# Routing of the later stages one iteration ahead, and VectorE's tile product behind two quarters of mixer work

## What was changed

- Each piece of the later stages' routing moves one iteration ahead: the choice from iterations 1 and 5 to 0 and 4, the places from 2 and 6 to 1 and 5, the tables from 0, 3 and 7 to 0, 2 and 6. In iteration 0 the second stage's table takes the slots of FIRST_FREE[0] and the third stage's choice those of FIRST_FREE[1].
- The quads over which GpSimd spreads the row scatters follow from LATE_PLACE by the unchanged line of ROW_QUADS, whose entries are (first quad, end) of stages 2, 3 and 4: they were (0, 2), (6, 10), (14, 20) and are (0, 2), (4, 10), (12, 20). The third stage has 40 such scatters and the fourth 32.
- The unrolled part of the loop ends after iteration 6 and no longer after 7.
- In each tile step VectorE does slot 1 (n = 4k + 1) ahead of the tile product. Slot 1 holds routing pieces in the early iterations and, of the mixer's pieces, only z_lo (n = 9).

```diff
--- before.py
+++ after.py
@@ -49,12 +49,14 @@
 
 
     LATE_S = 2
-    LATE_CHOICE, LATE_PLACE, LATE_TABLE = (1, 5), (2, 6), (0, 3, 7)
+    LATE_CHOICE, LATE_PLACE, LATE_TABLE = (0, 4), (1, 5), (0, 2, 6)
     LATE_COUNT = [8 * it for it in LATE_PLACE]
-    LATE_ITERS = 8
+    LATE_ITERS = 7
     LATE_T0 = S * B0[LATE_S]
 
     FREE = (1, 2, 5, 12, 13, 14, 17, 21, 25, 29)
+
+    FIRST_FREE = ((0, 1, 2, 3, 4, 5, 6, 7, 8, 10), (11, 12, 13, 14, 15, 17, 18, 19, 21, 22, 25, 29))
     CHOICE_STEPS, PLACE_STEPS, TABLE_STEPS = 13, 13, 21
     BLANKS = E - 1
     EPS = 1e-5
@@ -1261,11 +1263,16 @@
 
             def late_pieces(it, n):
 
-                if it in LATE_PLACE and n == 3:
+                if it in LATE_PLACE and n == 2:
                     copy_late_counts(LATE_PLACE.index(it) + LATE_S)
-                if n not in FREE:
+                if it == 0 and n in FIRST_FREE[0]:
+                    at_, of = FIRST_FREE[0].index(n), len(FIRST_FREE[0])
+                    for m in range(TABLE_STEPS * at_ // of, TABLE_STEPS * (at_ + 1) // of):
+                        table(1, m)
+                free = FIRST_FREE[1] if it == 0 else FREE
+                if n not in free:
                     return
-                at_, of = FREE.index(n), len(FREE)
+                at_, of = free.index(n), len(free)
                 if it in LATE_CHOICE:
                     for m in range(CHOICE_STEPS * at_ // of, CHOICE_STEPS * (at_ + 1) // of):
                         choose(LATE_CHOICE.index(it) + LATE_S, m)
@@ -1416,6 +1423,7 @@
                 beside(0)
                 if quad:
                     find_row(nxt, slot)
+                beside(1)
                 if not ends or i < TILES:
                     h = silu_h[:, k % 2, :]
                     dve.wait_ge(s_fs, i + 1)
@@ -1424,7 +1432,6 @@
                                     ).then_inc(s_fh, 1)
                 if quad:
                     find_weight(nxt, slot)
-                beside(1)
                 beside(2)
                 beside(3)
```

## The program it belongs to

```python
xn = _layernorm(x)                                  # x: (16, 512, 128)
s = _L0_attn_ref(xn, ...)                           # mixer:
#   z = layernorm(xn)*gamma + beta;  g, v = split(z @ in_w + in_b)
#   v = causal_dwconv7(v) + scan(v, sigmoid(log_decay)) @ mix_w + mix_b
#   s = xn + (sigmoid(g) * v) @ out_w + out_b
# experts:
#   logits = xn @ Wr; top 2 of 8, softmax over the two -> combine
#   h = silu(xn @ Wg[e]) * (xn @ Wu[e]);  eo = h @ Wd[e] / sqrt(12)
#   ffn = sum over the two experts of combine * eo
g = _silu(_L0_ffn_ref(xn, ...))
return x + s * g
```

## The kernel as it stood

| | |
|---|---|
| median of 3 runs | 657.81 us (656.26 to 657.88) |
| the profiled execution's own time | 659.55 us |
| its span in the trace | 657.5 us |
| TensorE busy | 588.2 us, 89% |
| VectorE busy | 514.4 us, 78% |
| ScalarE busy | 402.4 us, 61% |
| GpSimd busy | 384.3 us, 58% |
| mean granted clock of TensorE | 0.971 |
| VectorE's tile product (line 1423) | 142 times, 0.686 us each |

### Profiler output for the unedited kernel

How to read it: one execution, slowest core, us unless ns; L and a number is a source line. 1 busy time by engine, 2 the same in 40 slices (tenths; PEclk the granted TensorE clock), 3 DMA queues, 4 the chain that set the end, 5 groups by cost and what they waited for, 6 DMA issues and landing times.

```text
span 657.5 us, 14324 instructions
## 1 busy us (share of the span) xinstructions
PE 588.2 (89%) x3610; PEld 512.4 (78%) x3611; DVE 514.4 (78%) x1165; ACT 402.4 (61%) x902; POOL 384.3 (58%) x352
## 2 busy tenths in 40 slices
PE   1976999989999993899999999999999999998970
PEld 1976788868888883778888888888888878787860
DVE  7779688878988882679887868788887888988535
ACT  3787477575756561476666667575766666464642
POOL 2476777733678776723676867733334345748660
PEclk9999999999999997799999999999999999899995
DMA  8991321211222211301211212111111422545546
GB/s 195 330 271 48 93 71 51 74 33 35 59 63 68 63 47 40 82 24 39 63 55 58 63 57 59 57 41 33 41 32 36 166 64 67 170 137 170 164 150 191
DMA packets 69048, 58.47 MB, mean 89 GB/s; under 512 B 10400, under 2 KB 59680, under 8 KB 68992
## 3 DMA queue, kind: packets, MB, share of 16 engines
q1 hardware_dynamic: 59840, 38.64, 22.0%
q0 software_dynamic: 9152, 19.13, 9.0%
HBM read 33.48 MB, written 24.26 MB: 88 GB/s over the span
## 4 chain that ended last, share of the span: by engine, by line
PE 51%; DVE 9%; issue 4%; DMA 3%; POOL 3%; ACT 1%; SPq 0%; DVEq 0%; POOLq 0%; ACTq 0%
PE bank L1659 12%; PE bank L1470 9%; PE bank L1472 9%; PE bank L1471 9%; PE bank L1649 6%; PE bank L1588 4%; DVE acc_gates L1286 2%; DVE work L1423 2%; PE bank L1618 1%; DVE vpad L1293 1%; POOL sorted_x L604 1%; DMA sorted_x<-xn,rows 1%; POOL sorted_x L619 1%; DMA dn_w<-y_tok 1%; POOL y_tok L643 1%
## 5 line engine op out<-in xcount | busy, mean ns | idle before, releaser
L643 POOL DMA_INDIRECT y_tok<-work,to_row x142 | 166.3, 1171 | 159.1 <-ACT work L847 134.6
L604 POOL DMA_INDIRECT sorted_x<-xn,rows x128 | 137.1, 1071 | 49.0 <-issue 38.1
L1286 DVE SCALAR_TENSOR_TENSOR acc_gates<-vpad,params,acc_gates 128x512 f32<-128x512 f32 (+1 forms) x192 | 158.4, 825 | 1.1
L1659 PE MATMUL bank<-dn_w,hid_t 128*128 x1136 | 150.5, 275 | 1.0 <-ACT work L847 0.7
L1659 PEld LDWEIGHTS bank<-dn_w,hid_t 128*128 128x128 f32 x1136 | 138.1, 192 | 1.7 <-issue 1.4
L1470 PE MATMUL bank<-gu_w,xhl 128*128 x284 | 126.3, 445 | 6.0 <-ACT work L873 3.7
L880 ACT ACTIVATE hid_t<-bank 128x512 f32<-128x512 f32 x142 | 84.5, 595 | 72.7 <-PE bank L1649 72.2
L1423 DVE TENSOR_TENSOR work<-work,bank 128x512 f32<-128x512 f32 x142 | 97.4, 686 | 30.5 <-PE bank L1472 18.9
L1472 PE MATMUL bank<-gu_w,xhl 128*128 x284 | 113.7, 400 | 0.0
L1471 PE MATMUL bank<-gu_w,xhl 128*128 x284 | 112.4, 396 | 0.0
L1361 DVE TENSOR_TENSOR xhl<-bank,xhl 128x128 fp32r<-128x128 f32 x142 | 40.8, 287 | 75.9 <-ACT xhl L838 75.2
(11 more groups left out here) (164 smaller groups left out, 908.5 us busy)
## 6 DMA issues: line engine op xcount, KB each, us to landing
work<-sorted_x SPq DMA_DIRECT2D x142, 66.5 KB, 1.9
y<-y_tok SPq DMA_DIRECT2D x12, 512.0 KB, 5.2
xn<-in_L_attn_x_dram SPq DMA_DIRECT2D x8, 512.0 KB, 7.0
y<-in_L_attn_x_dram SPq DMA_DIRECT2D x16, 256.0 KB, 3.2
out_dram<-y SPq DMA_DIRECT2D x12, 256.0 KB, 2.3
y_tok<-work,to_row POOLq DMA_INDIRECT x142
gu_w<-in_L_ffn_Wg_dram SPq DMA_DIRECT2D x8, 256.0 KB, 6.5
gu_w<-in_L_ffn_Wu_dram SPq DMA_DIRECT2D x8, 256.0 KB, 6.1
```

The lines of the kernel that those rows point to most:

```text
L604: pool.indirect_dma_start(sorted_x[part_of(b)], bass.IndirectOffsetOnAxis(ap=rows[:, k, t:t + 1], axis=0), records[:, t, :], None).then_in ...
L643: pool.indirect_dma_start(y_tok[0 if t < PT0[1] else 1], bass.IndirectOffsetOnAxis(ap=to_row[:, t:t + 1], axis=0), y_ring[:, t % RING * D: ...
L1286: V.scalar_tensor_tensor(out=a, in0=vpad[:, c, k:k + T], scalar=dww_c[:, c * K + k:c * K + k + 1], in1=a, op0=ALU.mult, op1=ALU.add).then_ ...
L1659: last = mm(banks[YP][:, 0:D], hid_t[:, par, n * P:(n + 1) * P], dn_w[:, bass.ds(w + n * D, D)], start=(n == 0), stop=(n == HB - 1))
```

## A guess before measuring

GpSimd was taken to set the time around the change, though TensorE is never idle over most of the span. Sum: 657.8 - 18 (stall and slow clock gone) + 2 (tighter routing, later product) = 641.8 us, range 637 to 649.

## Timing with the edit

New time over old: 0.975, so faster.

The changed kernel takes 641.22 us (median of 4 runs, 640.82 to 641.83), the kernel before 657.3 us beside it: a ratio of 0.975, 95% interval 0.9728 to 0.9772, or 16.1 us less. The profiled execution took 641.24 us with a span of 639.2 us; that is 18.3 us less than the profiled one of before, which lay 2.2 us above its kernel's median.

A forecast was written before the change was run, and what follows sets the result against it.

The forecast's parts named there:

- TensorE waits for one load of a sorted tile, held up by GpSimd's queue: At tile 48, TensorE's transpose waits 11.1 us for a load that may start only after GpSimd's third-stage row scatters.
- The forecast shift of the blanks: GpSimd's eight blank scatters: 14 row scatters moved ahead at 1.32 us each, 18.5 us less queue before them.
- All of the missing work between 240 and 288 us, 18 us, comes back through that: TensorE from 240 to 288 us: idle time and slow clock behind it both go, giving back 18 us.
- The count of missing matmuls: TensorE from 240 to 288 us: 196 matmuls where some 316 would fit, at 106 per 16 us, worth 18 us.
- 2 us off, for tighter routing and for the later tile product: 2 us taken off the gain: routing packed tighter in the first iterations, and VectorE's product later behind some slots.
- Slower only if the later product holds TensorE up in each of 16 mixer iterations: Product about 0.7 us later per mixer iteration, 11 us in all, and boundary stall stays: 669 us; chance of slower 0.02.

## Review

### Why the time was right and its parts were not

**The main cause of the measured 16.1 us.** There are two separate gains. The larger, about 10 us, is the wider spread of the third stage's row scatters, which takes away TensorE's stall at tile 48, the stage's first tile. With the earlier routing and the spread alone the kernel took 647.7 us against 657.8, and the changed kernel with the third stage's scatters put back into quads 6 to 9 took 651.8 us and not 641.2. The smaller, about 6 us, is VectorE's order in the early iterations, slot 1 ahead of the tile product and the copy of the routing counts one slot earlier: those edits alone on the kernel before gave 651.3 us. The earlier routing has no gain of its own that was measurable: 651.8 us with the whole change but the third stage's scatters in their old quads, 651.3 us with VectorE's edits alone. It is what lets the scatters start at quad 4.

**"TensorE waits for one load of a sorted tile, held up by GpSimd's queue": right.** The kernel before had one wait of 11.1 us there; the changed one has none. The forecast shift of the blanks, 14 scatters of 1.32 us or 18.5 us, met 18.6 us measured, but partly by luck: with only the third stage's scatters put back they began at 246.8 us and not at 230.8, 16.1 us later. The other 2.6 us to the 249.4 us of before lie elsewhere, 2.0 us of them in a shorter wait for the rows' own transfers. The prediction also knew only TensorE's deadline. With 8 of the 14 scatters moved ahead TensorE's wait for the load was gone, yet the kernel took 644.3 us, 3.1 us more than the changed one. VectorE, which needs the first four tiles of the stage one step ahead of TensorE's work on them, waited 2.05 us for their loads.

**"All of the missing work between 240 and 288 us, 18 us, comes back through that": the term that was mis-sized.** The stretch does come back, 311 matmuls for 196, but two things made the hole. About 10 us of the median belong to the load of tile 48, its idle time and the 1.2 GHz clock behind it. A wait of 1.6 us at 272.7 us, and a second fall of the clock after it, were another cause in the same stretch: the transpose of the next tile waited for VectorE to copy the routing counts out of the bank that both use. With only that copy taken one slot earlier the kernel before took 653.2 us, 4.6 us less. In the profiled executions the loop iteration with that wait became 3.2 us shorter, and an earlier one with a like wait 2.0 us. The count of missing matmuls told the size of the hole rightly and said nothing on how many causes it had. (Three slices at 106 matmuls are 318 and not 316, which makes it 18.4 us.) It was also read from an execution 2.2 us above the median of its kernel, with a clock fall at 568 us that costs about 1.5 us and 4.18 us of waiting ahead of the blanks, where the other seven traces show 2.1 to 3.5.

**"2 us off, for tighter routing and for the later tile product": wrong in sign.** Slot 1 ahead of the product saved 3.6 us (644.9 us with it put back), although TensorE's wait for the product rose from 1.8 to 3.6 us. The prediction looked at that wait alone. The order also decides when VectorE's other results leave: with the old order TensorE waited 2.0 us more for the bank of the silu and 1.3 us more for the low half of the scanned state. Tighter routing does cost something: the first four iterations behind the opening one take 126.9 us in the changed kernel and 124.5 in the kernel before with both VectorE edits, 2.4 us more. A like wait for the copy, 1.82 us at 130 us, was left out of the sum altogether.

**"Slower only if the later product holds TensorE up in each of 16 mixer iterations": did not happen.** Iterations 8 to 14 take 214.3 us before and 214.9 after. Slot 1 holds one mixer piece in 32 slots there.

So 641.8 us met 641.2 because two errors cancelled, which is luck: the spread was given 18 us and brought 10, and the edits to VectorE and the routing were given a cost of 2 us and together brought 6.

**What a second theory got wrong.** Before the runs it was held that time won ahead of the stall is only waited off at it, so that VectorE's edits alone would give 653 us or more. They gave 651.3. Before the stall TensorE came earlier, and so did the load. GpSimd puts out the third stage's first row behind a result of TensorE's. With the copy edit alone that row went out at 169.0 us and not 171.0, and the last row 1.9 us earlier: the gain went through the queue whole. With both edits 1.7 us at the first row was 0.7 us at the last, and 1.9 us more came from a shorter wait for the rows' own transfers.

**What stays open.** The routing pieces' own cost was not run by itself: every kernel with the earlier routing also had the fourth stage's scatters from quad 12. Why the silu's bank is emptied later with the old order is read from waits alone, and the waits add up to 1.5 us of the 3.6. What sets the wait for the rows' own transfers is not known. Part of the copy's 4.6 us may be chance of phase, as it hangs on GpSimd's bias addition falling onto one VectorE instruction.

### What to carry to other kernels

When a chain of transfers must be done by a given tile, count the instructions of the engine that issues them from the event that starts it to the deadline, and start it early enough that the queue has slack. Ask which engines read the data and which of them needs it first: here VectorE was late with a load that was in time for TensorE. A hole in the busy time is a sum: follow every wait in it to its own releaser, the ones of 1 or 2 us behind the long one too, before it is given to one cause. And in an order of instructions look at all results that leave later or earlier, not only at the one that the change names.

### What the runs showed of the hardware

- **Some VectorE instructions are stretched while GpSimd adds.** In the kernel before a tap of 0.75 us took 2.10 us, and in the kernel with routing and spread alone an addition of 4 elements a partition took 1.69 us where 0.15 is usual, each over one GpSimd addition of 1.19 to 1.21 us. They ended 0.56 and 0.03 us behind it. GpSimd's additions kept their usual time. Both VectorE instructions read two operands from SBUF. The Trainium skill, in "SBUF — State Buffer", section "SBUF: two separate sides", says that such an instruction and a GpSimd one that reads SBUF lock each other out for a whole instruction. The ends agree to 0.2 us: GpSimd's end plus the usual time is 131.64 and 244.18 us, and VectorE ended at 131.45 and 244.06. It also says that the one that starts first gets the port; here VectorE's is recorded as starting 0.35 us ahead of GpSimd's (129.35 and 129.70 us) and was still the one stretched, which the records, rough on GpSimd, do not settle. Two operands may not be the whole condition: a type cast of one operand, mostly 0.17 us elsewhere, took 1.29 us beside such an addition with the third stage's rows from quad 5 (261.82 and 261.88 us).
- **A wait under 2 us can come just ahead of a fall of TensorE's clock.** With routing and spread alone TensorE, at the full clock, waited 1.8 us at 243.7 us, with shorter waits in the 8 us before, and the granted clock was 0.50 from 248 to 250 us, the 1.2 GHz level. In the kernel before it was so again from 276 to 278 us, after 1.6 us at 272.7 us; there the clock had come back from an earlier fall only some 4 us before. After 1.82 us at 130 us it stayed at 1.00. The iteration with the 1.8 us wait took 3.9 us more than with the copy in its new slot (37.3 against 33.4 us). The Trainium skill, in "TensorE: Matmul & The Clock Gate", section "What's actually happening", names the same two levels and ties them to how busy the engine has recently been; that three waits of about one length ended differently agrees with a rule on what went before, but no run here isolates it.
